# Four graph layers on one core: the second bias on TensorE, score splits without scaling, the diagonal cleared in the mask, a setup with the data first, and new orders

### What does this kernel compute?

```python
# layer 0: Wh = x @ W; s_i = Wh @ a1; s_j = Wh @ a2; out = elu(softmax_j(mask(leaky(s_i + s_j))) @ Wh)
# layer 1: mask = adj + eye > 0                        # the diagonal always takes part
for l in range(3):
    scores = leaky((x @ attn_w[l, :d])[:, :, None] + (x @ attn_w[l, d:])[:, None, :] + attn_b[l])
    attn = softmax(where(mask, scores, -inf), axis=-1)
    h = layernorm(x + attn @ x, g1[l], beta1[l])
    ff = gelu(h @ W1[l] + b1[l]) @ W2[l] + b2[l]       # 256 -> 1024 -> 256
    x = layernorm(h + ff, g2[l], beta2[l])
# layer 2: scores from x @ W_fc.T, out = elu(softmax_j(...) @ x)
# layer 3: Wh = x @ W; softmax over axis 1 (the rows i), out = leaky(attention @ Wh)
```

### What does the change do?

The second bias is split into three bf16 parts in three rows of an otherwise zero array, and a matmul with ones starts the accumulator with it; the GpSimd step and its semaphore go. The mean row keeps its high half in partition 0 and its low half in partition 32 of one array, so that one matmul adds both. The scores are split without the factor 0.8 (ScalarE scales when it copies); the row term takes fewer operations, and layer 3's column maximum is a step of its own. VectorE copies the diagonal out of the transposed mask and subtracts it there, and adds it back after layer 1, in place of the diagonal matmuls. The setup loads x, the weights and the first two adjacency chunks first; the other constants are loaded in the main block. PLAN and BEGIN are laid out anew for all stretches.

```diff
@@ setup, SyncE: order of the loads
-                for l in range(L): ... lnc, score_v, b1c ...; ab; a_col; W_fc; a0; a3; W0; (wait) W3
+                a0; W0; x[0]; W3; a3; a_col; W_fc; adj[0] chunks 0 and 1
@@ main block, SyncE
-                    load_x(0)
-                    load_adj(0)
+                    load_adj(0, 2)
                     load_x(1)
+                    load_constants()
                     load_adj(1)
@@ score_base
-                        if a in (1, 2, 3) and j // HC == half:
-                            k = j % HC
-                            pe.matmul(vu[:, T % 2, k * P:(k + 1) * P], ident_pos[:, :], maskD[g][:, j, :], start=False, stop=False)
@@ aggregate (last tile of a half, layers 0 and 2)
-                                pe.matmul(acc[:, c, 0:R], e_row, mnh[g][:, :], start=False, stop=False)
-                                last = pe.matmul(acc[:, c, 0:R], e_row, mnl[g][:, :], start=False, stop=True)
+                                last = pe.matmul(acc[:, c, 0:R], e_row, mn[g][:, :], start=False, stop=True)
@@ contract (k == 0)
-                            for i, wt in enumerate((w2h, w2l)):
-                                pe.matmul(acc[:, c, 0:D], ph[:, s, c * P:(c + 1) * P], wt[:, k, :],
-                                          start=(k == 0 and i == 0), stop=False)
+                                pe.matmul(acc[:, c, 0:D], ones_b[:, :], b2_rows[:, l, :], start=True, stop=False)
+                            for wt in (w2h, w2l):
+                                pe.matmul(acc[:, c, 0:D], ph[:, s, c * P:(c + 1) * P], wt[:, k, :], start=False, stop=False)
@@ GpSimd
-                        if name == "b2":
-                            pool.wait_ge(tr_ps, at(tr_ps, "tr", g, f"ffn{l}", half))
-                            pool.tensor_tensor(nodes(x_cur[g], half), nodes(x_cur[g], half),
-                                               lnc[:, l, 2:3, :].broadcast_to([P, HC, D]), ALU.add).then_inc(hb_made, 1)
@@ take_diagonal, put_diagonal (VectorE)
+                        dve.wait_ge(v_ps, TILES * (pass_index(g, "att", 0) + 1))
                         for part, cs in diag_parts(u8(maskT[g])):
                             last = dve.tensor_tensor(maskD[g][:, cs, :].bitcast(U8), part, ident_u8 ..., ALU.mult)
+                        link(last)
+                        for part, cs in diag_parts(u8(maskT[g])):
+                            last = dve.tensor_tensor(part, part, maskD[g][:, cs, :].bitcast(U8), ALU.subtract)
                         last.then_inc(diag_made, 1)
+                    def put_diagonal(g):
+                        dve.wait_ge(v_ps, TILES * (pass_index(g, "att", 3) + 1))
+                        for part, cs in diag_parts(u8(maskT[g])):
+                            last = dve.tensor_tensor(part, part, maskD[g][:, cs, :].bitcast(U8), ALU.add)
+                        last.then_inc(diag_put, 1)
@@ split_scores
-                        dve.tensor_scalar(c2[:, 0, cs], st[G][:, 0, cs], 1 - SLOPE, None, ALU.mult)
                         dve.tensor_scalar(n8t[G][:, cs], st[G][:, 1, cs], SLOPE - 1, None, ALU.mult)
-                        link(dve.tensor_copy(c2[:, 1, cs], st[G][:, 1, cs]))
@@ row term, layers 0 to 2
-   max, (max with own score), keep, scale by keep, add, leaky, flag, cterm, four split operations
+   max, flags, (max with own score), scale and add, leaky, cterm, four split operations
@@ PLAN, BEGIN: all stretches anew
...
```

More of the change, by code:

```diff
@@ L69 @@
[L69 to L80, removed]
@@ new lines @@
+        ("proj", 0, (0, 1), "A-1.893 P-1.906"),
+        ("proj", 0, (0, 2), "A-1.857 P-1.875"),
+        ("split", 0, (0, 0), "D-1.875"),
+        ("proj", 0, (0, 3), "A-1.821 P-1.844"),
+        ("mask", 0, (2,), "D-1.833"),
+        ("tr", 0, (0, 1), "A-1.786 P-1.812"),
+        ("mask", 0, (3,), "D-1.792"),
+        ("rows", 0, (0, 0), "A-1.75 P-1.781"),
+        ("proj", 0, (0, 4), "A-1.714 P-1.75"),
+        ("split", 0, (0, 1), "D-1.75"),
+        ("proj", 0, (0, 5), "A-1.679 P-1.719"),
@@ new lines @@
+        ("max", 0, (0, 0, (2, 3)), "D-1.708"),
+        ("proj", 0, (0, 6), "A-1.643 P-1.688"),
+        ("mask", 0, (4,), "D-1.667"),
+        ("proj", 0, (0, 7), "A-1.607 P-1.656"),
+        ("t", 0, (0, 0), "A-1.571 P-1.625"),
+        ("max", 0, (0, 0, (0, 1)), "D-1.625"),
+        ("s8", 0, (0, 0), "A-1.536 P-1.594"),
+        ("mask", 0, (5,), "D-1.583"),
+        ("mean", 0, (0,), "D-1.5 A-1.5 P-1.562"),
+        ("max", 0, (0, 0, (4, 5)), "D-1.542"),
+        ("rows", 0, (0, 1), "A-1.464 P-1.531"),
@@ L147 @@
[L147 to L155, removed]
+        ("proj", 1, (0, 1), "A9.3 P7.667"),
+        ("norm", 0, ("att0", 0), "D9.833 G8.06"),
@@ new lines @@
+        ("proj", 1, (0, 2), "A9.4 P8.125"),
+        ("proj", 1, (0, 3), "A9.5 P8.25"),
+        ("proj", 1, (0, 4), "A9.6 P8.375"),
+        ("proj", 1, (0, 5), "A9.7 P8.5"),
+        ("proj", 1, (0, 6), "A9.8 P8.625"),
+        ("proj", 1, (0, 7), "A9.9 P8.75"),
+        ("elu", 0, (0, 0), "D9.333 A9.1"),
+        ("clip", 0, (0, 0), "D9.167"),
+        ("stats", 0, ("att0", 0), "D9.5"),
+        ("split", 1, (0, 0), "D9.667"),
+        ("rows", 1, (0, 1), "A11.333 P10.25"),
+        ("rows", 1, (0, 0), "A11.667 P10.5"),
@@ new lines @@
+        ("split", 1, (0, 1), "D10.5"),
+        ("t", 1, (0, 0), "A12.333 P11.25"),
+        ("t", 1, (0, 1), "A12.667 P11.5"),
+        ("maskT", 1, (2,), "A13.25 P12.333"),
+        ("max", 1, (0, 0, (6, 7)), "D13.167"),
+        ("maskT", 1, (3,), "A13.5 P13.25"),
+        ("max", 1, (0, 1, (0, 1)), "D13.333"),
+        ("maskT", 1, (4,), "A13.75 P13.5"),
+        ("max", 1, (0, 0, (2, 3)), "D13.5"),
+        ("max", 1, (0, 1, (2, 3)), "D13.667"),
+        ("maskT", 1, (5,), "A14.143 P13.75"),
@@ new lines @@
+        ("max", 1, (0, 1, (4, 5)), "D13.833"),
+        ("max", 1, (0, 0, (4, 5)), "D14.111"),
+        ("maskT", 1, (6,), "A14.286 P14.125"),
+        ("max", 1, (0, 1, (6, 7)), "D14.222"),
+        ("maskT", 1, (7,), "A14.429 P14.25"),
+        ("max", 1, (0, 0, (0, 1)), "D14.333"),
+        ("rr", 1, (0,), "A14.571 P14.375"),
+        ("row_term", 1, (0,), "D14.444"),
+        ("s8", 1, (0, 0), "A14.857 P14.5"),
+        ("take", 0, ("att", 0, 1), "D14.556"),
+        ("clip", 0, (0, 1), "D14.667"),
@@ L164 @@
+        ("diag", 0, (), "D4.25"),
         ("s8", 1, (0, 1), "A5.5 P4.75"),
-        ("cols", 0, (1, (6, 7)), "D4.8"),
-        ("rows", 0, (1, 0), "A7.5 P6.5"),
+        ("cols", 0, (1, (4, 5)), "D4.75"),
+        ("cols", 0, (1, (6, 7)), "D5.5"),
         ("split", 0, (1, 1), "D6.5"),
[L168 to L173, removed]
@@ L185 @@
[L185 to L190, removed]
+        ("rows", 0, (1, 0), "A8.333 P6.6"),
+        ("rows", 0, (1, 1), "A8.667 P6.8"),
+        ("s8", 0, (1, 0), "A9.5 P7.5"),
+        ("split", 0, (1, 0), "D8.333"),
+        ("take", 1, ("att", 0, 0), "D8.667"),
+        ("t", 0, (1, 0), "A10.667 P10.167"),
@@ new lines @@
+        ("maskT", 1, (7,), "A14.429 P14.25"),
+        ("max", 1, (0, 0, (0, 1)), "D14.333"),
+        ("rr", 1, (0,), "A14.571 P14.375"),
+        ("row_term", 1, (0,), "D14.444"),
+        ("s8", 1, (0, 0), "A14.857 P14.5"),
+        ("take", 0, ("att", 0, 1), "D14.556"),
+        ("clip", 0, (0, 1), "D14.667"),
+        ("elu", 0, (0, 1), "D16.333 A14.714"),
+        ("cols", 0, (1, (2, 3)), "D14.778"),
+        ("mean", 1, (0,), "D18.5 A16.5 P14.875"),
+        ("cols", 0, (1, (0, 1)), "D14.889"),
@@ L278 @@
-        ("cols", 1, (1, (2, 3)), "D14.8"),
-        ("take", 1, ("att", 0, 1), "D14.9"),
+        ("rows", 0, (1, 0), "A8.333 P6.6"),
+        ("rows", 0, (1, 1), "A8.667 P6.8"),
+        ("s8", 0, (1, 0), "A9.5 P7.5"),
+        ("split", 0, (1, 0), "D8.333"),
+        ("take", 1, ("att", 0, 0), "D8.667"),
+        ("t", 0, (1, 0), "A10.667 P10.167"),
+        ("clip", 1, (0, 0), "D10.333"),
+        ("elu", 1, (0, 0), "D10.667 A10.333"),
+        ("t", 0, (1, 1), "A11.333 P10.667"),
+        ("s8", 0, (1, 1), "A11.667 P10.833"),
@@ new lines @@
+        ("cols", 1, (1, (2, 3)), "D1.5"),
+        ("norm", 1, ("att0", 1), "D6.5 G3.06"),
+        ("stats", 1, ("att0", 1), "D3.667"),
+        ("cols", 1, (1, (0, 1)), "D4.5"),
+        ("rows", 1, (1, 0), "A8.333 P6.6"),
+        ("s8", 1, (1, 0), "A8.667 P6.8"),
+        ("split", 1, (1, 0), "D8.25"),
+        ("cols", 1, (1, (4, 5)), "D8.5"),
+        ("take", 0, ("att", 1, 0), "D8.75"),
+        ("norm", 0, ("att1", 0), "D10.75 G9.06"),
+        ("stats", 0, ("att1", 0), "D10.25"),
+        ("t", 1, (1, 0), "A10.5 P10.333"),
@@ new lines @@
+        ("tr", 0, ("ffn0", 0), "D14.125 A11.5 P10.5"),
+        ("cols", 1, (1, (6, 7)), "D10.5"),
+        ("max", 1, (1, 0, (4, 5)), "D12.5"),
+        ("norm", 0, ("att1", 1), "D16.5 G14.06"),
+        ("split", 1, (1, 1), "D14.25"),
+        ("max", 1, (1, 0, (0, 1)), "D14.375"),
+        ("max", 1, (1, 0, (2, 3)), "D14.5"),
+        ("rows", 1, (1, 1), "A16.5 P14.6"),
```

(253 more changed lines are left out.)

927 lines of the change are left out of this document (344 added, 583 removed), and 28 rows, old and new, of the table BEGIN.

### What did one profiled run look like?

The page is one execution under the profiler, slowest core; times in us unless marked ns, Lnnn a source line. Parts: engine busy times, 40 slices in busy tenths (PEclk is TensorE's granted clock), DMA queues, the critical chain, the costliest instruction groups (busy, mean ns, idle before and its releaser), DMA issues. The chain is left out here.

```text
span 3487.5 us, 51213 instructions
## 1 busy us (share of the span) xinstructions
PE 3216.2 (92%) x17725; PEld 2296.0 (66%) x17908; DVE 2935.4 (84%) x8645; ACT 1567.5 (45%) x2727; POOL 310.8 (9%) x214
## 2 busy tenths in 40 slices
PE   5899899999999999999998999999999899999997
PEld 3666666666666666666676766666666666666665
DVE  4798888898789888899778988889877998888886
ACT  3434444434544444443454444444445344444443
POOL 0011110100001111110000111111000011111000
PEclk9999999999999999999999999999999999999999
DMA  5100101011100000002010000000200000000000
GB/s 165 45 16 1 49 1 49 1 67 43 37 13 1 1 25 1 37 19 91 13 37 1 1 25 1 37 1 31 79 25 25 1 1 25 1 25 1 1 1 25
DMA packets 43904, 88.92 MB, mean 25 GB/s; under 512 B 5984, under 2 KB 27904, under 8 KB 43648
## 3 DMA queue, kind: packets, MB, share of 16 engines
q1 hardware_dynamic: 43648, 85.65, 7.3%
HBM read 70.96 MB, written 14.68 MB: 25 GB/s over the span
## 5 line engine op out<-in xcount | busy, mean ns | idle before, releaser
L1296 PE MATMUL acc<-feat,p 128*128 128x258 f32 x4096 | 972.5, 388 | 36.3 <-ACT p L1455 32.2
L1296 PEld LDWEIGHTS acc<-feat,p 128*128 128x128 f32 x4096 | 777.0, 192 | 190.5 <-ACT p L1455 48.7
L1455 ACT ACTIVATE p<-xt,st 128x512 f32<-128x512 f32 x640 | 448.3, 720 | 657.3 <-DVE xt L1751 635.1
L1751 DVE SCALAR_TENSOR_TENSOR xt<-s_row,n8t,vu 128x512 f32<-128x512 f32 x768 | 552.6, 745 | 124.5 <-PE vu L1275 71.8
L1336 PE MATMUL vu<-yT,w1h 128*128 128x512 f16 x1536 | 459.5, 381 | 24.6 <-ACT ph L1467 9.1
L1464 ACT ACTIVATE p<-vu,b1c 128x512 f32<-128x512 f32 x384 | 264.0, 688 | 417.5 <-PE vu L1336 410.8
L1573 DVE CUSTOM_DVE_ANT_0 junk<-t_row,mask 128x512 bf16<-128x512 f32 x640 | 440.9, 739 | 3.3 <-ACT t_row L1419 2.1
L1479 POOL TENSOR_TENSOR rstd<-vare,neg_half 128x4 f32<-128x4 f32 x160 | 191.4, 1196 | 2826.5 <-DVE vare L1624 2826.5
L1350 PE MATMUL acc<-w2h,ph 128*128 128x256 f16 x1536 | 357.3, 273 | 1.8 <-DVE x_cur L1665 0.7
L1350 PE MATMUL acc<-w2l,ph 128*128 128x256 f16 x1536 | 357.0, 273 | 0.0
L1270 PE MATMUL vu<-maskT,ident_big 128*128 128x512 fp8e4 x768 | 298.8, 389 | 53.3 <-DVE xt L1751 43.3
(11 more groups left out here) (150 smaller groups left out, 4130.4 us busy)
## 6 DMA issues: line engine op xcount, KB each, us to landing
adj_sb<-in_adj_dram SPq DMA_DIRECT2D x64, 512.0 KB, 4.1
x_in<-in_x_dram SPq DMA_DIRECT2D x8, 1024.0 KB, 6.4
out_dram<-x_cur SPq DMA_DIRECT2D x16, 512.0 KB, 3.0
adj_sb<-in_L_gnn_W_dram SPq DMA_DIRECT2D x6, 1024.0 KB, 6.9
w1h<-w_split SPq DMA_DIRECT2D x9, 512.0 KB, 3.2
w1l<-w_split SPq DMA_DIRECT2D x9, 512.0 KB, 4.2
w2h<-w_split SPq DMA_DIRECT2D x9, 512.0 KB, 6.1
w2l<-w_split SPq DMA_DIRECT2D x9, 512.0 KB, 7.1
```

What stands on the lines that cost most here:

```text
L1296: last = pe.matmul(acc[:, c, 0:R], p32[:, s, c * P:(c + 1) * P], moving(g, a)[:, j, :], start=(j == 0), stop=(j == NC - 1 and a not in (0, ...
L1455: act.activation(p32[:, s, :], xt[:, A % RING, :], ACT.Exp, bias=t_j).then_inc(p_made, 1)
L1751: dve.scalar_tensor_tensor(out=xt[:, A % RING, :], in0=s8_row[g][:, half * HALF:(half + 1) * HALF], scalar=n8t[g][:, j:j + 1], in1=vu[:, T ...
```

### How fast was the old version?

| what | value |
|---|---|
| time, median of 3 runs | 3495.29 us (3494.31 to 3495.32) |
| the profiled execution's own time | 3489.31 us |
| its span | 3487.5 us |
| TensorE matmul busy | 3216.2 us (92%) |
| VectorE busy | 2935.4 us (84%) |
| ScalarE busy | 1567.5 us (45%) |
| GpSimd busy | 310.8 us (9%) |
| mean granted TensorE clock | 0.977 |

### What happened to the run time?

Run time went down by 0.84%.

The changed kernel takes 3464.41 us (median of 4 runs, 3462.65 to 3468.74). The kernel before took 3494.8 us on the same chip. The ratio is 0.9916, with a 95% interval of 0.9899 to 0.9933: 30.4 us less. The profiled execution took 3462.65 us, its span is 3460.9 us.

A forecast was written before the change was run, and what follows sets the result against it. TensorE was taken to bound the kernel (92% of the span, VectorE 84%). Setup -15, TensorE work -3, and VectorE chains with new orders -15 sum to -33 us: 3460 us, between 3420 and 3492, chance 0.85 for faster.

The forecast's parts named there:

- The setup: Kernel start: loading x, weights and two adjacency chunks first removes the 12.0 us wait, few of 21.3 us: -15 us.
- TensorE's work: On TensorE: second-bias matmuls +21 us, mean row's low half gone -14 us, diagonal matmuls gone -10 us; net about -3 us.
- VectorE, GpSimd and the orders: On VectorE: scaling operations -32 us, diagonal passes +22 us; GpSimd's 118.7 us disappears; shorter chains and new orders -15 us.
- The other new operations: Mean row's low half -14 us, diagonal matmuls -10 us on TensorE; split scaling -32 us, diagonal passes +22 us on VectorE.
- The other side: VectorE's diagonal passes and maxima precede score tiles, 43.3 us wait doubles, others grow as much: about 3505 us; slower chance 0.09.

### Why was the prediction right in size and wrong in part of its reasons?

The forecast was 3460 us, faster by 33 us; the kernel took 3464.41 us, faster by 30.4 us, within the forecast range of 3420 to 3492 us. The gain has two main causes. The setup that loads the data first is worth 11.6 us: with it alone the kernel before took 3479.7 us against 3491.3 us. The rest comes from taking the bias adds off GpSimd together with the new orders, and neither half of that pays alone. With all new operations under the old orders the ratio to the kernel before was 0.9992; with the new orders and the bias back on GpSimd it was 1.0019; with both as changed it is 0.9916.

**The setup, forecast -15 us: right in kind, too large.** The forecast said that the 12.0 us wait for x goes and a few of the 21.3 us before it, with none of it hidden. TensorE's two waits did fall by 19.3 us, and its transposes of x start at 16.05 us in place of 35.41 us. But part of it was given back. With the setup alone a new wait of TensorE for a mask costs 6.5 us. In the changed kernel the constants queue ahead of the second graph's adjacency, VectorE waits 12.21 us for a mask of that graph, and its first score tile stands behind that mask. With the constants moved behind that adjacency the first tile came at 56.76 us in place of 64.17 us and the kernel took 3454.4 us, 0.9894 of before (interval 0.9878 to 0.9911, which overlaps that of the changed kernel, 0.9899 to 0.9933). TensorE in the changed kernel, which had been busy 6.55 us of the 10 us ahead, also ran from 40 to 70 us at the lower clock (granted 0.50); with the constants moved the mean there was 0.77.

**TensorE's work, forecast -3 us: the sum stands, its use did not.** The bias matmuls start 0.11 us apart as forecast, 192 of them make 21 us, and TensorE's busy time is 3217.8 us after 3216.2 us (some 9 us more than that before, counting the matmuls that its trace lacks). But a net sum of matmuls says nothing on what the bias step is worth, since its other side lies on GpSimd and VectorE.

**VectorE, GpSimd and the orders, forecast -15 us: this is the step that failed in its reasons.** It said that VectorE gains little on balance, and counted GpSimd's 118.7 us of bias adds as work that merely disappears. VectorE's busy time fell by 70.2 us, although the diagonal steps put 20.7 us on it. Its own operations gain little, as forecast: with the old orders and the adds still on GpSimd, the other new operations took its busy time from 2928.5 to 2921.4 us; with the adds gone as well it was 2866.8 us. While GpSimd adds, VectorE's operations with both inputs in SBUF stand still: 2.83 us in place of 0.68 us for a maximum beside an add. 48 idle adds put into the changed kernel, on whose result nothing waits, cost 47 us (ratio 1.005 against 0.9916), so the adds cost time by the hold-up, without any wait for the sum. The Trainium skill states this on the page "SBUF — State Buffer", section "Who interferes with whom": a VectorE instruction with two SBUF inputs contends with a GpSimd instruction that reads SBUF, and whichever comes second blocks for the whole of the other. The traces agree for the adds: the held maximum ends 0.55 us after the add, close to its own 0.68 us, and score tiles, with one input in PSUM, last 744 ns beside an add and 745 ns elsewhere. They do not for GpSimd's small powers, which read SBUF too: maxima beside one last 684 ns, the others 687 ns.

The bias itself put back on GpSimd cost 36 us although 21 us of matmuls went, 57 us in all; what the 10 us beyond the idle adds are was not tried. That the forecast of 15 us came near what this part gave, some 17 to 19 us beside the setup, is luck. It was set as a small part of the short waits, and the sum of TensorE's waits outside the setup did not fall (208.9 us before and after).

**The other new operations were forecast to pay a little.** By themselves they did not. With the old orders and the bias still on GpSimd, the diagonal in the mask, the shorter splits and row terms and the single mean matmul made the kernel 8 us slower than the setup alone (0.9989 against 0.9965). In one place the diagonal steps, 2.6 us of VectorE, stand just ahead of a score tile and TensorE's wait grows from 3.00 to 5.10 us. Whether they make up all of the 8 us was not tried, and they stood at places that were chosen for that run.

**The other side.** The forecast named as the way to a slower kernel that the wait for VectorE's score tiles doubles, from 43.3 us, and that others grow too. It did double, to 86.2 us, and the wait for ScalarE's feed-forward activations grew from 9.1 to 24.1 us. But the wait for ScalarE's exponentials fell from 34.5 to 14.1 us (the larger part of its group), that for the row term from 16.9 to 2.9 us, and the two setup waits by 19.3 us; all waits together went from 242.2 to 222.9 us. Naming one wait was not enough. The price of that way, 3505 us, was also added up wrong: a doubling by 43 us and as much again from other waits make 87 us, which on top of the -33 us gives about 3549 us; 3505 us counts the 43 us once.

**TensorE's clock, which the forecast left out.** From the kernel with the new setup alone to the changed kernel the span is 16.8 us shorter, but TensorE's waits fall by only 3.4 us (226.3 to 222.9 us). What also changes is the time at the lower of its two levels (1.2 and 2.4 GHz): 184 us with the setup alone, 155 us in the changed kernel, 208 us with all new operations under the old orders, 190 us with the idle adds. TensorE was busy for 136, 113, 156 and 146 us of it. The two matmuls of a score tile start 0.40 us apart at the lower level and 0.22 us at the higher, so about half of such busy time is lost; that is an estimate. By it some 11 us of the gain beside the setup, 21 us of the 26 us between the old and the new orders, and 16 us of the 47 us that the idle adds cost come by way of the clock. Whether the clock follows from where the waits fall is not shown: no run here changes one without the other.

What stays open is which of the new places carry the 26 us between old and new orders, and how they raise the clock: they were only exchanged as a whole.

### What carries over to other kernels?

An add moved to GpSimd to spare the busier engines is not free: price it by what VectorE does beside it, and look for operations of one group whose mean is longer than that of their undisturbed copies. Orders that are tuned for one set of operations should be laid out anew when the operations change, and operations and orders should be judged together. When loads are moved out of the way of the first data, see what stands behind them in the queue next, and which engine's order that holds up. When TensorE's waits do not account for a difference, compare the granted clock of the two runs before explaining it by an engine.

### What did the runs show of the hardware that was not expected?

An add of GpSimd over 128 x 1024 elements (2.47 us on average) can hold a VectorE operation of 8 elements per partition until it ends: four of the 24 maxima with a node's own score took 2.21 us in the kernel before, and the mean was 506 ns there and 147 ns without the adds. An operation with one input in SBUF can be held as well: three of the 64 masks (128 x 1024 elements, int32 to uint8) took 2.84 to 2.85 us beside an add, where those beside none took 0.69 us on average. It goes the other way as well: an add that began 0.02 us ahead of a maximum of 0.68 us took 2.91 us, where another took 2.36 us:

```profile
316.17 2.36 POOL L1483 TENSOR_TENSOR x_cur<-x_cur,ln_const 128x1024 f32<-128x1024 f32 x1 [6.55 <-PE misc L1172]
```

GpSimd's small powers of 128 x 4 elements, 160 in each kernel, show no such effect in the kernel after: the maxima beside one last 684 ns, the others 687 ns.
